# Head with selected first tiles; six small groups joined in twos, and plain groups of three tiles between the first four joined pairs

## The chip, the core and the metric

The kernel runs on one core of a Trainium2 chip. The metric is the device time of one execution in microseconds (us). The engines are TensorE (PE, its weight loads PEld), VectorE (DVE), ScalarE (ACT), GpSimd (POOL) and SyncE (SP), which only issues DMAs here. ACT and POOL issue some DMAs too.

## The reference

```python
d, batch, out_dim = (64, 512, 512)
pw = x[:, pairs[:, 0]] * x[:, pairs[:, 1]]                                # 2016 pairs
tp = x[:, trips[:, 0]] * x[:, trips[:, 1]] * x[:, trips[:, 2]]            # 41664 triples
feats = jnp.concatenate([x, pw, tp], axis=1)
h = feats @ W + b                                                         # W: 43744 x 512, float32
mu = jnp.mean(h, axis=-1, keepdims=True)
var = jnp.var(h, axis=-1, keepdims=True)
y = jax.nn.relu((h - mu) * jax.lax.rsqrt(var + 1e-5) * gamma + beta)
```

## The kernel before, in words

**The work in groups.** The triples (i, j, k) with the first index i form group i: their part of h is x_i times (products of the pairs behind i) @ (their rows of W). The pair products are one list shared by all groups, transposed (feature down the partitions, batch along the row), and cut from its end into 16 tiles of 128 pairs: tile 1 holds the last pairs, tile 16 the first pairs and some of the 64 plain features. A group with n tiles uses tiles 1 to n. Group -1 is the pair features themselves (16 tiles, scale 1). What does not fill a tile goes to 36 "packs" at the end.

**A product.** The numbers are float32, and TensorE takes them as `fp32r`. Each operand is therefore split in two, hi and lo: ACT casts (`w_hi`, L786; `a_hi`, L750) and DVE subtracts (`w_lo`, L815; `a_lo`, L808). `three` (L899 to L901) does hi·hi, lo·hi and hi·lo, each a matmul of a 128x128 tile by 128x512. One tile for the whole batch is 12 matmuls. A *unit* is what ACT and DVE split in one go: a single tile (12 matmuls), or one or two tiles of a product of a joined pair (6 matmuls for each).

**Plain groups** (`plain_group`) run tile after tile into four PSUM banks. Then DVE adds x_i times the banks to `acc` (a *drain*, L842), four of them for the group, in the DVE's program behind the split of the unit two further on (`DRAIN_LEAD`).

**Joined pairs** (`JOINED`). Two groups i and k are computed together for their common chunks (a chunk is two tiles; `_c` chunks, at most 6) in seven products P1 to P7 where eight would be needed otherwise, each into two banks: P1, P5, P2, P6, P3, P7, E (extra tiles of group i alone), P4. This takes sums and differences of pair tiles (`K` and `S` operands, POOL L703 to L708, by `sums_of`), of weights (DVE, *adds* T1 to T4, L832), and 14 drains for a pair.

**Order.** There is no scheduler: the lists `UNITS`, `LOADS`, `DRAINS`, `ADDS` and `BUILD_AT` are made by the code above `build`, and each engine runs its own list in order. `HEAD` comes first: before, nine parts of groups that stand alone (the tiles above `CAP` = 12 and the like, from tile 16 down, 16 units), then fifteen plain groups (39 down to 24, 49 units); 65 units in all. Then 13 joined pairs, (20, 27) first, then the packs.

**The pair tiles** are built by gathering rows of `x_t` into `left` and `right` by many DMAs (L610 and L635 on SP; L765, L768 on ACT), multiplying on POOL (L693, `multiply`), casting on ACT and subtracting on DVE (`BUILD_AT` says before which unit; ACT is two units ahead, `ACT_LEAD`). POOL stores each product to `p_list` (L677). DVE's split at unit 2 also waits for the input `x`, the bias, and for `scales_ready`, which POOL gives by the memset at L723.

**Loads.** Weights of the head are loaded by ACT's queue (`load_head`, L761), those of joined pairs by SP's (`load`, L591), where all gathers of the 16 tiles stand ahead of them.

## Time and profile before

| | us |
|---|---|
| median of 3 runs | 902.31 (900.37 to 902.6) |
| the profiled execution | 902.17 |
| its span, first to last instruction | 900.4 |
| PE busy | 859.6 (95%) |
| DVE busy | 710.8 (79%) |
| ACT busy | 314.2 (35%) |
| POOL busy | 128.1 (14%) |
| mean granted TensorE clock | 0.992 |

"Busy" is the time in which an engine has an instruction under way; the rest is idle, and a wait is put down to what released it. Matmuls overlap in the records, so the distance from start to start is their price, not the recorded length. The chain that ended last consists of PE for 87% of the span and of DVE for 7%.

### The profile page before, as it was taken

What the parts mean: (1) busy time and instruction counts of PE and PEld (TensorE: products, weight loads), DVE (VectorE), ACT (ScalarE), POOL (GpSimd) and SP (SyncE); (2) the same over time, 40 slices, a digit from 0 to 9 for tenths busy, and PEclk for the clock granted to TensorE, in tenths of its full rate; (3) what the DMA queues carried; (4) which work ended last, traced back from release to release, by engine and by line L of the source; (5) the groups of instructions that cost most, each with busy time, mean ns of one, the idle gap of its engine ahead of it and who ended that gap; (6) DMA issues with size and microseconds to landing.
All of it is one profiled execution on the core that took longest, in us unless ns stands there. A gap on an engine that the chain in (4) does not pass through costs nothing.

```text
span 900.4 us, 10597 instructions
## 1 busy us (share of the span) xinstructions
PE 859.6 (95%) x3762; PEld 707.6 (79%) x3762; DVE 710.8 (79%) x808; ACT 314.2 (35%) x376; POOL 128.1 (14%) x148
## 2 busy tenths in 40 slices
PE   1699999999999999999999999999999999999996
PEld 1487788888888888888887878888888888888885
DVE  1389976538899989888989999998988988965426
ACT  2133223313233433343333333433333335444321
POOL 2605332000000000000514050320503200000000
PEclk9799999999999999999999999999999999999999
DMA  9656544215032423426683673937539271459801
GB/s 222 207 170 200 175 163 162 67 42 198 13 117 83 153 88 112 134 89 211 218 257 130 240 215 121 324 117 253 167 121 311 91 264 71 130 171 251 215 1 48
DMA packets 75363, 142.22 MB, mean 158 GB/s; under 512 B 9597, under 2 KB 9597, under 8 KB 75309
## 3 DMA queue, kind: packets, MB, share of 16 engines
...
## 4 chain that ended last, share of the span: by engine, by line
PE 87%; DVE 7%; issue 3%; SPq 1%; POOL 1%; DMA 1%; ACT 0%; DVEq 0%; POOLq 0%
PE psum L899 29%; PE psum L900 29%; PE psum L901 29%; DVE acc L842 2%; DVE w_lo L815 2%; DVE w_raw L832 1%; SPq L610 1%; DMA right<-x_t 1%; DVE a_lo L808 1%; POOL prod L693 0%; SPq L635 0%; POOL p_list L677 0%; ACT w_hi L786 0%; DVE prod L891 0%; POOL sums L703 0%
## 5 line engine op out<-in xcount | busy, mean ns | idle before, releaser
L899 PE MATMUL psum<-w_hi,a_hi 128*128 128x512 f32 x1254 | 490.9, 391 | 33.5 <-DVE w_lo L815 33.4
L900 PE MATMUL psum<-w_lo,a_hi 128*128 128x512 f32 x1254 | 489.2, 390 | 0.0
L901 PE MATMUL psum<-w_hi,a_lo 128*128 128x512 f32 x1254 | 489.1, 390 | 0.0
L786 ACT CAST w_hi<-w_raw 128x1024 fp32r<-128x1024 f32 (+2 forms) x331 | 278.2, 859 | 537.3 <-PE psum L901 223.2
L815 DVE TENSOR_TENSOR w_lo<-w_raw,w_hi 128x1024 fp32r<-128x1024 f32 (+2 forms) x331 | 343.9, 1061 | 54.6 <-ACT w_hi L786 53.6
L899 PEld LDWEIGHTS psum<-w_hi,a_hi 128*128 128x128 f32 x1254 | 236.3, 188 | 86.9 <-DVE w_lo L815 37.7
L901 PEld LDWEIGHTS psum<-w_hi,a_lo 128*128 128x128 f32 x1254 | 236.2, 188 | 49.5
L900 PEld LDWEIGHTS psum<-w_lo,a_hi 128*128 128x128 f32 x1254 | 236.3, 188 | 48.6
L842 DVE SCALAR_TENSOR_TENSOR acc<-psum,scale,acc 128x512 f32<-128x512 f32 x274 | 190.8, 745 | 98.5 <-PE psum L901 98.3
L832 DVE TENSOR_TENSOR w_raw<-w_raw 128x1024 f32<-128x1024 f32 (+1 forms) x124 | 150.7, 1215 | 0.7 <-DMA w_raw<-w 0.6
L693 POOL TENSOR_TENSOR prod<-left,right 128x512 f32<-128x512 f32 (+1 forms) x52 | 73.8, 1425 | 492.0 <-DMA right<-p_list 467.9
L808 DVE TENSOR_TENSOR a_lo<-prod,a_hi 128x1024 fp32r<-128x1024 f32 (+1 forms) x10 | 10.4, 1042 | 23.2 <-POOL scale L723 13.2
L677 POOL DMA_DIRECT2D q_list<-prod x36 | 20.9, 580 | 10.7 <-POOL prod L693 10.1
L703 POOL TENSOR_TENSOR sums<-prod 128x256 f32<-128x256 f32 x6 | 7.2, 1199 | 72.1 <-DVE a_lo L808 72.1
L750 ACT CAST a_hi<-prod 128x1024 fp32r<-128x1024 f32 (+1 forms) x10 | 8.7, 875 | 11.1 <-POOL prod L693 11.1
L808 DVE TENSOR_TENSOR a_lo<-left,a_hi 128x1024 fp32r<-128x1024 f32 (+2 forms) x11 | 12.3, 1122 | 0.0
L750 ACT CAST a_hi<-left 128x1024 fp32r<-128x1024 f32 (+2 forms) x11 | 10.6, 968 | 0.0
L808 DVE TENSOR_TENSOR a_lo<-right,a_hi 128x1024 fp32r<-128x1024 f32 x8 | 9.8, 1220 | 0.0
L879 DVE TENSOR_TENSOR acc<-psum,acc 128x512 f32<-128x512 f32 x4 | 2.7, 687 | 8.4 <-PE psum L901 8.4
L750 ACT CAST a_hi<-sums 128x1024 fp32r<-128x1024 f32 x6 | 6.3, 1049 | 8.2 <-POOL sums L708 8.2
L677 POOL DMA_DIRECT2D p_list<-prod x16 | 9.1, 569 | 0.0
L750 ACT CAST a_hi<-right 128x1024 fp32r<-128x1024 f32 x8 | 8.4, 1047 | 0.0
...
## 6 DMA issues: line engine op xcount, KB each, us to landing
...
q_list<-prod POOLq DMA_DIRECT2D x35, 256.0 KB, 3.5
w_raw<-w ACTq DMA_DIRECT2D x10, 512.0 KB, 4.4
left<-q_list SPq DMA_DIRECT2D x9, 512.0 KB, 6.3
p_list<-prod POOLq DMA_DIRECT2D x16, 256.0 KB, 2.9
```

Source lines behind the costliest of these rows:

```text
L610: sp.dma_start(dst, src).then_inc(gathered[f % GATHER], 16)
L677: pool.dma_start(dst, src).then_inc(p_stored[s], 16)
L693: nc.gpsimd.tensor_tensor(prod[0:rows, prod_slot(f), :], left[0:rows, s, :], right[0:rows, s, :], ALU.mult).then_inc(prod_ready, 1)
L750: last = nc.scalar.copy(hi, src)
L786: nc.scalar.copy(w_hi[0:rows, unit.ring:unit.ring + unit.width, :], w_raw[0:rows, unit.raw:unit.raw + unit.width, :]).then_inc(hi_ready, 1)
L808: last = nc.vector.tensor_tensor(lo, src, hi.bitcast(F32), ALU.subtract)
L815: nc.vector.tensor_tensor(w_lo[0:rows, unit.ring:unit.ring + unit.width, :], w_raw[0:rows, unit.raw:unit.raw + unit.width, :], w_hi[0:rows ...
L832: nc.vector.tensor_tensor(to, first, second, ALU.subtract).then_inc(t_ready, 1)
L842: nc.vector.scalar_tensor_tensor(out=acc[:, at.m, :], in0=psum[:, at.bank, :], scalar=scale[:, at.m, at.column:at.column + 1], in1=acc[:, ...
L899: nc.tensor.matmul(psum[:, bank, :], hi, wh, start=start, stop=False, skip_group_check=True)
L900: nc.tensor.matmul(psum[:, bank, :], hi, wl, start=False, stop=False, skip_group_check=True)
L901: return nc.tensor.matmul(psum[:, bank, :], lo, wh, start=False, stop=stop, skip_group_check=True)
```

## The change

**Selected first tiles.** Tiles 1 and 2 of the pair list are no longer gathered. A new input `sel` (64 x 512, ones and zeros) and `x_t` are loaded into two free weight slots, and four matmuls on TensorE (plain float32, 64 rows) pick the left and right factors of both tiles into PSUM banks 4 to 7. ACT copies the right factor out, DVE multiplies, casts and subtracts (`build_first`).

**The head** begins with five plain groups of two tiles and group 31 (units 0 to 12, tiles 1 to 3 only), then the parts that stand alone (tiles 16 to 13): 26 units. Tiles 3 and 4 are gathered first, then 16 to 13, then 5 to 12. `BUILD_AT` is new: S1 before unit 4, K2 at 6, S2 at 8, T16 to T13 at 9 to 12, then K3 to K5 up to unit 25, S5, K6 and S6 in the second, third and fourth joined pair.

**Joined:** (26, 30), (25, 29), (24, 28) stand ahead of (20, 27), each two chunks and one extra tile; (10, 9) and (8, 7) are turned to (9, 10) and (7, 8). **Between:** behind the first three pairs stand the plain groups 34, 33, 32 (three tiles each), behind the fourth tile 11 of group 8, all loaded by SP. In all 328 units instead of 331, 3726 matmuls of lines L959 to L961 instead of 3762, 288 drains instead of 278, 136 adds instead of 124.

POOL's memset for `scales_ready` (L759 in the new file) now comes first; the sixteen scale columns (L768) come behind tiles 3 and 4.

```diff
+def selections():
+    sel = np.zeros((D, SELECTED * 2 * P), np.float32)
+    for f in range(SELECTED):
+        for p0, rows, j, k in pair_runs(PT - 1 - f):
+            for r in range(rows):
+                sel[j, f * 2 * P + p0 + r] = 1.0
+                sel[k + r, f * 2 * P + P + p0 + r] = 1.0
...
-JOINED = [(20, 27), (19, 23), (18, 22), (13, 17), (12, 16), (14, 21), (11, 15),
-          (10, 9), (8, 7), (6, 5), (4, 3), (2, 1), (0, -1)]
+JOINED = [(26, 30), (25, 29), (24, 28), (20, 27), (19, 23), (18, 22), (13, 17), (12, 16), (14, 21), (11, 15),
+          (9, 10), (7, 8),
+          (6, 5), (4, 3), (2, 1), (0, -1)]
...
-HEAD = [(g, ALONE[g], tiles_of(g)) for g in (-1, *range(GROUPS)) if g in ALONE and ALONE[g] <= tiles_of(g)]
-HEAD[:2] = [(-1, PT - 1, PT), HEAD[1], (-1, ALONE[-1], PT - 2)]
+BETWEEN = dict(enumerate(SMALL[5:8] + [h for h in _alone if h[1] <= CAP]))
+HEAD = SMALL[:5] + SMALL[8:] + [h for h in _alone if h[1] > CAP]
...
+    if _q in BETWEEN:
+        _g, _lo, _hi = BETWEEN[_q]
+        _slots = [CHUNKS * n + 2 for n in range(_hi - _lo + 1)] if _lo == 1 else [RAW - 1]
+        plain_group(len(HEAD) + _q, _g, _lo, _hi, _slots, 4)
...
-CHUNK_ORDER = [8, 7, 6, 1, 2, 3, 4, 5]
+CHUNK_ORDER = [1, 2, 8, 7, 3, 4, 5, 6]
...
+            sp.dma_start(x_at, x_t).then_inc(start_in[0], 16)
...
+            act.dma_start(sel_at, sel).then_inc(start_in[1], 16)
...
+                if u < SELECTED:
+                    act.wait_ge(selected, u + 1)
+                    nc.scalar.copy(right[:, u, :], psum[:, SELECT_BANK + 2 * u + 1, :]).then_inc(factor_copied, 1)
...
+            def build_first(f):
+                dve.wait_ge(factor_copied, f + 1)
+                to = prod[:, prod_slot(f), :]
+                nc.vector.tensor_tensor(to, psum[:, SELECT_BANK + 2 * f, :], right[:, f, :], ALU.mult).then_inc(first_prod, 1)
+                dve.wait_ge(first_prod, f + 1)
+                hi, lo = tile_place(f + 1)
+                src = to.rearrange("p (v b) -> p v b", v=2)
+                nc.vector.tensor_copy(hi, src).then_inc(first_hi, 1)
+                dve.wait_ge(first_hi, f + 1)
+                nc.vector.tensor_tensor(lo, src, hi.bitcast(F32), ALU.subtract).then_inc(a_ready, 1)
...
+            pe.wait_ge(start_in[0], 16)
+            pe.wait_ge(start_in[1], 16)
+            for c in range(2 * SELECTED):
+                last = nc.tensor.matmul(psum[:, SELECT_BANK + c, :], w_raw[0:D, 2 * CHUNKS - 1, c * P:(c + 1) * P], x_at, start=True, stop=True)
+                if c % 2:
+                    last.then_inc(selected, 1)
```

ACT at the start of the program, before: the right factors of two tiles are loaded, and the first cast is of a product (`a_hi<-prod`) that POOL made.

```order
L761 DMA w_raw<-w 128x2x512
L765 DMA right<-x_t 63x512
L765 DMA right<-x_t 33x512
L761 DMA w_raw<-w 128x3x512
L768 DMA right<-x_t 16x512
L768 DMA right<-x_t 13x512
L768 DMA right<-x_t 48x512
L768 DMA right<-x_t 13x512
L768 DMA right<-x_t 32x512
L768 DMA right<-x_t 6x512
L750 ACT_TABLE_LOAD
L750 CAST a_hi<-prod 128x512 x2
```

The same place now, from the split of unit 2 to that of unit 7: `a_hi<-prod 128x1024` is K2 (tiles 3 and 4), `a_hi<-sums` is S2, `a_hi<-prod 128x512` is tile 16. Ahead of these rows stand two DMAs, the copies of the two selected factors out of PSUM (L815), three weight loads, the splits of units 0 and 1 and S1.

```order
L826 CAST w_hi<-w_raw 128x512
L805 DMA w_raw<-w 128x2x512
L826 CAST w_hi<-w_raw 128x512
L794 CAST a_hi<-prod 128x1024
L826 CAST w_hi<-w_raw 128x512
L805 DMA w_raw<-w 128x3x512
L826 CAST w_hi<-w_raw 128x512
L794 CAST a_hi<-sums 128x1024
L826 CAST w_hi<-w_raw 128x512
L794 CAST a_hi<-prod 128x512
L805 DMA w_raw<-w 128x4x512
L826 CAST w_hi<-w_raw 128x512
```

The gathered factors have gone from ACT, and the cast of tile 16 stands ahead of the split of unit 7 (the last row), which itself needs only tile 2.

POOL, before, up to the scale columns (L723 is the memset that gives `scales_ready`).

```order
L693 TENSOR_TENSOR prod<-left,right 128x512 x4
L677 DMA p_list<-prod 128x512 x4
L693 TENSOR_TENSOR prod<-left,right 128x512 x2
L703 TENSOR_TENSOR sums<-prod 128x256
L704 TENSOR_TENSOR sums<-prod 128x256
L706 TENSOR_TENSOR sums<-sums,prod 128x256
L708 TENSOR_TENSOR sums<-prod,sums 128x256
L677 DMA p_list<-prod 128x512 x2
L723 MEMSET scale 128x4
L728 TENSOR_TENSOR scale<-scale 128x4 x13
```

And now, from the stores of tiles 1 and 2 up to the multiplication of tiles 16 to 13 (`L731 ... x4`). The memset L759 is POOL's first instruction, S1's sums are the next four.

```order
L712 DMA p_list<-prod 128x512 x2
L731 TENSOR_TENSOR prod<-left,right 128x512 x2
L744 TENSOR_TENSOR sums<-prod 128x256
L745 TENSOR_TENSOR sums<-prod 128x256
L747 TENSOR_TENSOR sums<-sums,prod 128x256
L749 TENSOR_TENSOR sums<-prod,sums 128x256
L712 DMA p_list<-prod 128x512 x2
L768 TENSOR_TENSOR scale<-scale 128x4 x16
L728 MEMSET right 32x512
L731 TENSOR_TENSOR prod<-left,right 128x512 x4
```

The memset has moved from behind six products to the front; the scale columns stand ahead of the products of tiles 16 to 13.

DVE where the first joined pair begins, before: `w_lo` is the split of a unit, `w_raw<-w_raw` an add, `acc` the drains, `a_lo<-sums` the operand S5.

```order
L808 TENSOR_TENSOR a_lo<-sums,a_hi 128x1024
L815 TENSOR_TENSOR w_lo<-w_raw,w_hi 128x512 x4
L842 SCALAR_TENSOR_TENSOR acc<-psum,scale,acc 128x512 x4
L815 TENSOR_TENSOR w_lo<-w_raw,w_hi 128x512 x5
L842 SCALAR_TENSOR_TENSOR acc<-psum,scale,acc 128x512 x4
L815 TENSOR_TENSOR w_lo<-w_raw,w_hi 128x512 x3
L832 TENSOR_TENSOR w_raw<-w_raw 128x1024
L815 TENSOR_TENSOR w_lo<-w_raw,w_hi 128x1024 x2
L832 TENSOR_TENSOR w_raw<-w_raw 128x1024
L842 SCALAR_TENSOR_TENSOR acc<-psum,scale,acc 128x512 x4
```

And now, where K5 is `a_lo<-prod`.

```order
L893 SCALAR_TENSOR_TENSOR acc<-psum,scale,acc 128x512 x4
L866 TENSOR_TENSOR w_lo<-w_raw,w_hi 128x512
L859 TENSOR_TENSOR a_lo<-prod,a_hi 128x1024
L866 TENSOR_TENSOR w_lo<-w_raw,w_hi 128x512
L883 TENSOR_TENSOR w_raw<-w_raw 128x1024
L893 SCALAR_TENSOR_TENSOR acc<-psum,scale,acc 128x512 x4
L866 TENSOR_TENSOR w_lo<-w_raw,w_hi 128x1024
L893 SCALAR_TENSOR_TENSOR acc<-psum,scale,acc 128x512 x4
L866 TENSOR_TENSOR w_lo<-w_raw,w_hi 128x1024
L883 TENSOR_TENSOR w_raw<-w_raw 128x1024
L893 SCALAR_TENSOR_TENSOR acc<-psum,scale,acc 128x512 x4
L866 TENSOR_TENSOR w_lo<-w_raw,w_hi 128x1024
```

Before, thirteen splits of one tile and three sets of four drains stood around the first add; now four sets of four drains, K5 and two adds stand among five splits.

## Rows read from the trace of the kernel before

**Rows 1.** Page, part 1: engine, busy us (share of span), instructions.
```profile
PE 859.6 (95%) x3762; PEld 707.6 (79%) x3762; DVE 710.8 (79%) x808; ACT 314.2 (35%) x376; POOL 128.1 (14%) x148
```

**Rows 2.** Windows: stretch, length, busy us (instructions) of PE, PEld, DVE, ACT, POOL; clock.
```profile
60.00:120.00 60.00, 57.25 (x249) 46.10 (x248) 57.51 (x74) 16.46 (x25) 21.75 (x25) 1.00 0.57 180
...
212.95:240.15 27.20, 27.20 (x121) 22.52 (x120) 23.94 (x30) 8.40 (x10) 0.00 (x0) 1.00 0.21 71
...
400.00:500.00 100.00, 99.29 (x437) 81.38 (x436) 90.28 (x93) 36.07 (x41) 25.09 (x24) 1.00 0.63 205
...
500.00:600.00 100.00, 98.28 (x431) 80.47 (x430) 92.69 (x90) 37.93 (x41) 23.67 (x24) 1.00 0.63 203
...
893.10:900.40 7.30, 0.01 (x1) 0.00 (x0) 3.87 (x11) 1.46 (x3) 0.00 (x0) 0.70 0.19 73
```

**Rows 3.** Windows: the first twelve matmuls, and the twelve behind the long wait.
```profile
19.39:23.57 4.18, 4.18 (x12) 3.34 (x13) 1.84 (x3) 2.12 (x5) 3.20 (x5) 1.00 1.09 270
...
38.15:43.12 4.97, 4.97 (x12) 3.91 (x13) 4.44 (x8) 0.71 (x2) 3.19 (x12) 0.54 0.37 108
```

**Rows 4.** Timeline, PE: start, us, instruction, [idle before <-releaser].
```profile
19.39 0.79 PE L899 MATMUL psum<-w_hi,a_hi 128*128 128x512 f32 x1 [19.39 <-DVE w_lo L815]
...
38.15 0.79 PE L899 MATMUL psum<-w_hi,a_hi 128*128 128x512 f32 x1 [8.97 <-DVE w_lo L815]
```

**Rows 5.** Timeline, DVE, the same stretch.
```profile
36.80 0.69 DVE L808 TENSOR_TENSOR a_lo<-prod,a_hi 128x512 fp32r<-128x512 f32 x1 [13.23 <-POOL scale L723]
...
38.02 2.71 DVE L842 SCALAR_TENSOR_TENSOR acc<-psum,scale,w_raw 128x512 f32<-128x512 f32 x4
...
41.25 1.28 DVE L815 TENSOR_TENSOR w_lo<-w_raw,w_hi 128x512 fp32r<-128x512 f32 x2
```

**Rows 6.** Timeline, ACT: a cast, then two weight loads issued (ACTq).
```profile
16.66 0.62 ACT L750 CAST a_hi<-prod 128x512 fp32r<-128x512 f32 x1 [6.75 <-POOL prod L693]
16.67 1.28 ACTq L761 DMA_DIRECT2D w_raw<-w  x2
```

**Rows 7.** Timeline, POOL, up to the scale columns.
```profile
32.53 0.72 POOL L703 TENSOR_TENSOR sums<-prod 128x256 f32<-128x256 f32 x1
...
35.35 1.12 POOL L677 DMA_DIRECT2D p_list<-prod  x2
...
36.47 0.12 POOL L723 MEMSET scale<- 128x4 f32 x1
...
36.67 3.01 POOL L728 TENSOR_TENSOR scale<-scale 128x4 f32<-128x4 f32 x13
```

**Rows 8.** Timeline, SP: DMAs issued (xcount) and the time it takes.
```profile
8.95 0.39 SPq L637 DMA_DIRECT2D w_raw<-b  x1
...
20.62 5.63 SPq L610 DMA_DIRECT2D left<-x_t  x16
...
95.72 1.65 SPq L610 DMA_DIRECT2D right<-x_t  x5
```

**Rows 9.** DMA issues: KB each, median us from issue to landing.
```profile
w_raw<-w ACTq DMA_DIRECT2D x10, 512.0 KB, 4.4
...
out<-right SPq DMA_DIRECT2D x2, 256.0 KB, 2.0
...
w_raw<-b SPq DMA_DIRECT2D x1, 256.0 KB, 7.9
```

**Rows 10.** Lines by form, DVE, 212.95 to 300: xcount | busy us, mean ns.
```profile
L842 DVE SCALAR_TENSOR_TENSOR acc<-psum,scale,acc 128x512 f32<-128x512 f32 x44 | 30.9, 746 | 11.9 <-PE psum L901 11.8
```

**Rows 11.** Timeline, DVE, inside a joined pair, POOL idle.
```profile
309.68 1.22 DVE L815 TENSOR_TENSOR w_lo<-w_raw,w_hi 128x1024 fp32r<-128x1024 f32 x1
310.81 1.22 DVE L832 TENSOR_TENSOR w_raw<-w_raw 128x1024 f32<-128x1024 f32 x1
```

**Rows 12.** Timeline, DVE and POOL, inside a later joined pair, POOL multiplying.
```profile
477.47 2.31 DVE L815 TENSOR_TENSOR w_lo<-w_raw,w_hi 128x1024 fp32r<-128x1024 f32 x1
...
477.35 1.34 POOL L693 TENSOR_TENSOR prod<-left,right 128x512 f32<-128x512 f32 x1
```

More of the change, by code:

```diff
@@ L234, in plain_group @@
         _slot_lo[s] = u + 1
-    return u, first, i
+    for m in range(BT):
+        add_drain(u, first + m, m, ONE if i < 0 else i)
 _regions = {"B11": 0, "B12": CHUNKS, "B21": 2 * CHUNKS, "B22": 3 * CHUNKS}
@@ L551, in build @@
         _sum = [0] * GATHER
-        for f in range(PT + PACKS):
+        for f in range(SELECTED, PT + PACKS):
             _sum[f % GATHER] += 16 * (len(gather_left(f)) + len(gather_right(f)))
```

127 lines of the change are left out of this document (72 added, 55 removed).

## The prediction

> **What bounds the kernel.** The page's first part: PE is busy for 95% of the span, DVE for 79% [rows 1]. To see whether PE is at its pace, take a stretch without a wait: the first joined pair, 120 matmuls, takes 27.20 us, so a matmul costs 0.2267 us [rows 2]. 3762 of them are 852.8 us. PE starts at 19.39 [rows 4] and its last matmul ends at 893.1, where a tail of 7.3 us begins [rows 2]. 893.1 - 19.4 - 852.8 = 20.9 us are waits and slow clock behind the start. They lie at four places. (a) PE stands for 9.0 us until 38.15 [rows 4]. It is put down to DVE, and DVE itself was idle for 13.23 us, released by POOL's scale line [rows 5]: the memset of 0.12 us that stood behind the products and sums [rows 7]. (b) The granted clock: the first twelve matmuls take 4.18 us and the twelve behind the wait 4.97, with 0.54 granted, where 2.72 is the full pace [rows 3]; 1.5 and 2.25 us. (c) From 60 to 120, 249 matmuls instead of 265, 3.6 us, with DVE busy for 57.5 of 60: here DVE is the bound [rows 2]. (d) The rest, about 4.2 us, from 400 to 600, where the counts are 437 and 431 [rows 2]. So the sum is: start, matmuls at 0.2267, what is waited, tail.
>
> **What the change takes from TensorE.** Six plain groups (27 tiles, 324 matmuls) become three joined pairs of 84 + 12: 288. That is 36 matmuls, 8.2 us; 3726 x 0.2267 = 844.6. Turning (10, 9) and (8, 7) changes no count.
>
> **The start.** PE waits for x_t and `sel`, 128 KB each, issued first on two queues at 0.75. Landing: 2.0 us for 256 KB in the quiet tail, 4.4 for 512 KB, 7.9 for the bias in the crowded start [rows 9]. I take 2.8, as both are ahead of the crowd: 3.5. The selection matmuls are plain float32, a form with no row here. From below it is a matmul of the clock at rest, 4.97/12 = 0.41; from above I take what this kernel pays for a product at full precision, three such: 1.24. I choose the upper, since the operands are not split: two matmuls, 2.5 us, 6.0. Then ACT: copy 0.62, three weight loads issued at 0.64 each, split of unit 0 0.62 [rows 6]: 9.2. DVE meanwhile multiplies (0.75, as a drain reads PSUM [rows 10]), casts and subtracts (0.69 each [rows 5]), done by 8.9. The split on DVE, 0.69, gives 9.9 for unit 0 instead of 19.4: 9.5 us gained. The clock is partly up by then; 1.0 us is left of the 1.5.
>
> For the selection matmul, a row for float32 is lacking, and the Trainium skill ("FP8 and Floating Point Precision", TensorE Precision Notes) says that true FP32 takes four passes through the array. By that, as an estimate, it would be 1.66 us each at the rested clock, the start 0.8 us later and the kernel at 879.
>
> **The wait on POOL goes, another comes.** (a) and its cold clock, 9.0 + 2.25, are gone, since the memset stands first. What is late next? Follow tile 16. ACT must cast it ahead of the split of unit 7, which needs only tile 2. POOL makes it last of a chain. SP issues 29 DMAs at 0.36 [rows 8] before x and bias: about 12.2; they land 2.0 to 7.9 later [rows 9], I take 17.2. At unit 2 DVE waits for them, splits unit 3 (0.6), drains four times (2.7) and ends S1 (1.13): 21.7. POOL then forms S2's sums (2.83), stores two (1.12), adds sixteen scale columns at 0.23 (3.7) [rows 7], clears a few rows (0.5) and multiplies (1.3) [rows 12]: 31.1. ACT casts, issues a load and splits unit 7 (0.62 + 0.64 + 0.62), DVE 0.69: 33.7. PE, at 9.9 + 1.0 + 7 x 2.72, wants unit 7 at 29.9. So it waits 3.8 us. From below 0 (x and bias land early, PE starts later); from above 6.5 (they land after 7.9 us). Only ACT's place in line makes this wait.
>
> **The entry into the joined pairs.** DVE's own pace, from start to start: 1.13 for a split or an add of two tiles [rows 11], 0.68 for a drain and 0.62 for one tile [rows 5]. From the start of unit 22 on PE to that of unit 30 DVE has one set of four drains and the split of unit 24 (2.7 + 0.6), and then K5, the adds T1, T2 and T3, the splits of 26 to 30 (9 x 1.13), the split of 25 (0.6), three sets of four drains (8.1) and two of two (2.7): 24.9 us in all, where PE takes 8 x 2.72 = 21.8. DVE cannot run ahead, since it drains only what PE has finished. So 3.2 us are waited. POOL is forming S5 and multiplying for K6 at about this time. In the later pairs a split beside a POOL multiplication took 2.31 instead of 1.22 [rows 11, 12]; one such meeting adds 1.1. I take 4.3, with 0 and 8 as ends.
>
> A rule of the Trainium skill speaks here ("SBUF — State Buffer", Who interferes with whom): a DVE instruction with two SBUF inputs contends with a GpSimd instruction that reads SBUF. The trace agrees, 2.31 against 1.22, while drains with one input in PSUM keep their 0.746. Taken in full it is the third rival below.
>
> **The rest.** A joined pair and its plain group are 132 matmuls, 29.9 us; DVE has 11 x 1.13 + 4 x 0.62 + 18 x 0.68 = 27.2, with an operand S5 or S6 28.3. That fits, so this is hidden; without the plain group between it would not be (22.6 + 1.1 against 21.8). Uneven places inside: 1.2 us in all. The first pair of 120 matmuls shows 23.94 us of DVE in 27.20 and no wait [rows 2]. Loads: the pairs' stand on SP behind 90 DMAs of the last eight gathers, 32 us from about 31, so free by 64, and are wanted by 80; 0. (d) stays at 4.2: the same pairs meet the same POOL work. Tail the same.
>
> **Sum.** 9.9 + 844.6 + 1.0 + 3.8 + 4.3 + 1.2 + 4.2 + 7.3 = 876.3, and 1.8 us lie around the span (902.17 - 900.4): 878.1. Against the profiled 902.17, which is 0.1 from the median, that is -8.2, -9.5 and -6.4: about 24 us or 2.7%.
>
> **Rivals.**
> 1. *No new wait in the head.* x and bias land within 2 us and unit 7 is not held; half of the entry's wait is hidden by tiles split ahead. 878 - 3.8 - 2 = 872. For it: the queues hold less at the start than before. Against: POOL's chain alone gives 2.3 us even without the landing.
> 2. *The start is crowded.* x_t and `sel` take as the bias, 7.9, so +5 at the start, of which the wait for unit 7 takes back 3; and tiles 3 and 4, gathered in the same crowd, are late for K2, +4: 884. For it: the bias's 7.9 us [rows 9]. Against: it stood behind thirty other DMAs, and these two stand first.
> 3. *DVE becomes the bound in the pairs.* Four multiplications and two sets of four sums fall into units 26 to 60; at 1.1 and 0.5 us each 8.4 us, which the spare of 1.6 us a pair can't take: 885. For: rows 12. Against: sums are short, and meet a drain as often as a split.
> 4. *Slower: the pairs' weights come late.* Before, SP ended its last gather at 97.4 [rows 8]. If the chain of gather, product and operand still paces it so, the first pair's weights land at 101.8, and P1 starts at 103.5 instead of 85: +18.5, and 2.25 for the clock, 899. From gathers that end after 101 the kernel is slower than before. For: every gather waits for the product four before it, and products for operands. Against: these operands now stand before units 16 to 23 instead of 28 to 53.
>
> **Chances.** Forecast 0.51 (874 to 882), rivals 0.17, 0.13, 0.13 and 0.06. The range 870 to 889 leaves out half of the fourth and the far ends. A change under 0.3% (2.7 us) can't be told from none; only the fourth rival gets there, about two thirds of it beyond: faster 0.94, same 0.02, slower 0.04.
>
> **What would show it.** In the profile after: 3726 matmuls of the three lines and a pace of 0.2267; PE's first split product near 9.9 (over 13: the start was wrong); no wait on the scale memset; PE's longest wait behind the start at unit 7, near 30 to 34, with DVE's split waiting for ACT and ACT for `prod` of POOL (none there: rival 1); DVE at nine tenths or more from 74 to 101 with PE short of about 14 to 19 matmuls there; splits of two tiles at 1.22 us on the mean between 100 and 200 (over 1.4: rival 3); SP's first pair load issued by 80 (else rival 4). Wrong altogether if the pace of a matmul differs, or if PE waits anywhere in 100 to 400 for more than 3 us.

## The result and the profile after

| | before | after |
|---|---|---|
| median of 4 runs each | 901.34 us | 890.72 us (890.28 to 891.91) |
| the profiled execution | 902.17 | 890.28 |
| its span | 900.4 | 888.5 |

The ratio is 0.9885, with a 95% interval of 0.9864 to 0.9905: 10.6 us faster. The direction was right, the size was not. The forecast was 878, the range 870 to 889, and 24 us of gain.

First the page of the changed kernel, its line on the engines (busy us, share, instructions), which answers to [rows 1]:

```profile
PE 861.9 (97%) x3734; PEld 703.1 (79%) x3734; DVE 744.1 (84%) x832; ACT 321.7 (36%) x374; POOL 129.4 (15%) x149
```

Then its windows (stretch, length, busy us and instructions of PE, PEld, DVE, ACT and POOL, granted clock, DMA share, GB/s), to set against [rows 2] and [rows 3]. The lines from 11.27, 16.48 and 38.50 on hold twelve matmuls each and the wait behind them, where full pace is 2.72 us; the one from 32.17 on holds unit 6 and the wait ahead of unit 7; 74 to 105 is the entry into the joined pairs.

```profile
11.27:16.48 5.21, 5.21 (x13) 4.11 (x13) 3.36 (x4) 1.10 (x2) 3.63 (x4) 1.00 1.11 303
16.48:21.16 4.68, 2.93 (x14) 2.07 (x12) 2.70 (x2) 2.67 (x4) 4.05 (x5) 1.00 0.97 241
32.17:38.50 6.33, 2.88 (x13) 2.06 (x11) 1.85 (x2) 2.85 (x5) 6.25 (x15) 1.00 0.32 108
38.50:42.87 4.37, 3.02 (x12) 2.17 (x12) 4.37 (x7) 1.81 (x4) 3.23 (x5) 1.00 1.03 313
60.00:120.00 60.00, 54.54 (x226) 42.81 (x225) 56.35 (x65) 17.69 (x24) 15.96 (x18) 0.97 0.48 154
74.00:105.00 31.00, 26.29 (x110) 20.16 (x110) 29.73 (x36) 8.69 (x11) 6.78 (x8) 1.00 0.59 196
400.00:500.00 100.00, 98.75 (x435) 81.11 (x434) 92.38 (x91) 35.44 (x39) 23.70 (x24) 1.00 0.66 216
500.00:600.00 100.00, 99.19 (x438) 81.64 (x437) 90.90 (x88) 37.46 (x40) 24.55 (x24) 1.00 0.60 191
881.20:888.50 7.30, 0.04 (x1) 0.00 (x0) 3.90 (x11) 1.46 (x3) 0.00 (x0) 0.65 0.19 72
```

DVE has risen from 79% to 84%. Unit 0 takes 5.21 us, 0.43 a matmul, as at half clock. The clock's column reads 1.00 there, but the trace has its first record of the clock at 16.4 us; ahead of that the pace must be read instead. From 400 to 600 PE stands a little better than before (435 and 438 matmuls against 437 and 431), and the tail is again 7.3 us. From 60 to 120 it is 226 matmuls, where before it was 249: the stretch where DVE was the bound before is worse now. From 74 to 105 PE gets 110 matmuls, where 31 us hold 137.

Now the timeline of the changed kernel (start, us, engine, instruction, idle before and its releaser): PE, ACT, DVE and POOL one below the other, to set against [rows 4] to [rows 7]. The last two lines of DVE and the last of POOL belong to the entry, the line of 24.26 is operand S1.

```profile
4.18 7.16 PE L952 MATMUL psum<-w_raw 64*128 64x512 f32 x8 [4.18 <-DMA w_raw<-sel]
11.27 0.79 PE L959 MATMUL psum<-w_hi,a_hi 128*128 128x512 f32 x1
...
38.50 0.50 PE L959 MATMUL psum<-w_hi,a_hi 128*128 128x512 f32 x1 [3.45 <-DVE w_lo L866]
...
35.48 0.62 ACT L794 CAST a_hi<-prod 128x512 fp32r<-128x512 f32 x1 [4.38 <-POOL prod L731]
...
10.38 0.68 DVE L866 TENSOR_TENSOR w_lo<-w_raw,w_hi 128x512 fp32r<-128x512 f32 x1
...
18.46 3.24 DVE L866 TENSOR_TENSOR w_lo<-w_raw,w_hi 128x512 fp32r<-128x512 f32 x2 [3.03 <-ACT w_hi L826]
...
24.26 1.21 DVE L859 TENSOR_TENSOR a_lo<-sums,a_hi 128x1024 fp32r<-128x1024 f32 x1
...
82.57 2.73 DVE L893 SCALAR_TENSOR_TENSOR acc<-psum,scale,acc 128x512 f32<-128x512 f32 x4 [0.38 <-PE psum L961]
85.21 3.95 DVE L866 TENSOR_TENSOR w_lo<-w_raw,w_hi 128x512 fp32r<-128x512 f32 x1
...
18.02 2.52 POOL L731 TENSOR_TENSOR prod<-left,right 128x512 f32<-128x512 f32 x2
...
30.57 3.07 POOL L768 TENSOR_TENSOR scale<-scale 128x4 f32<-128x4 f32 x16
...
34.16 5.44 POOL L731 TENSOR_TENSOR prod<-left,right 128x512 f32<-128x512 f32 x4
...
86.07 2.53 POOL L731 TENSOR_TENSOR prod<-left,right 128x512 f32<-128x512 f32 x2
```

The first split product starts at 11.27 instead of 19.39. There is no wait for the scale memset. PE waits 3.45 us at 38.50, that is, ahead of unit 7, and ACT's cast of `prod` at 35.48 was released by POOL, whose sixteen sums of scale columns (30.57) stand ahead of its four products (34.16): the wait that the prediction worked out, in its place and nearly its size. What was not expected is the line of 18.46: two splits of one tile take 3.24 us instead of 1.28, while POOL multiplies from 18.02 on.

At the entry the split that begins at 85.21 takes 3.95 us where one tile takes 0.68, and ends at 89.16, half a us after POOL's two multiplications (86.07 + 2.53 = 88.60). It begins 0.86 us ahead of the first of them, while POOL is still issuing the stores of its products.

The kernel before had the same meeting twice, in the stretch that the prediction put down to DVE's sum of work ([rows 2], 60 to 120). These are DVE's and POOL's lines of its timeline there:

```profile
86.35 4.43 DVE L815 TENSOR_TENSOR w_lo<-w_raw,w_hi 128x512 fp32r<-128x512 f32 x2
...
103.62 4.09 DVE L815 TENSOR_TENSOR w_lo<-w_raw,w_hi 128x512 fp32r<-128x512 f32 x2
...
87.68 2.54 POOL L693 TENSOR_TENSOR prod<-left,right 128x512 f32<-128x512 f32 x2
...
104.61 2.54 POOL L693 TENSOR_TENSOR prod<-left,right 128x512 f32<-128x512 f32 x2
```

Two splits of one tile take 1.28 us elsewhere [rows 5], so each meeting held DVE for about 3 us (4.43 - 1.28 and 4.09 - 1.28), and DVE's 57.5 busy us of 60 hold these 6 us of standing still. Behind them PE waited 0.78 us until 95.20 and 0.32 until 112.14.

The terms of the sum against the trace after. Each wait and each loss by the clock is the time between the first matmuls of neighbouring units, less the unit's matmuls at 0.2267 us:

| term | forecast | after |
|---|---|---|
| start of the first split product | 9.9 | 11.3 |
| 3726 matmuls at 0.2267 | 844.6 | 844.6 |
| clock at unit 0 | 1.0 | 2.5 |
| unit 1 | 0 | 2.0 |
| the wait for tile 16 (units 6 to 8) | 3.8 | 5.4 |
| units 14 to 19 | 0 | 1.2 |
| entry (units 23 to 28) | 4.3 | 7.8 |
| inside the first pairs | 1.2 | 3.0 |
| pairs from 400 to 530 | 4.2 | 3.2 |
| tail | 7.3 | 7.3 |
| span | 876.3 | 888.3 (measured 888.5) |

### The profile page after: what moved, and what is told of

It is laid out like the page before. It is cut to its first block, busy times and chain, and to the rows that moved or that the text cites. A ratio compares the mean times of both kernels' runs of the same rounds, so it can differ in the third digit from the quotient of the medians.

```text
span 888.5 us, 10553 instructions
## 1 busy us (share of the span) xinstructions
PE 861.9 (97%) x3734; PEld 703.1 (79%) x3734; DVE 744.1 (84%) x832; ACT 321.7 (36%) x374; POOL 129.4 (15%) x149
## 4 chain that ended last, share of the span: by engine, by line
PE 81%; DVE 10%; issue 4%; POOL 2%; DMA 1%; SPq 1%; ACT 0%; DVEq 0%; ACTq 0%; POOLq 0%
PE psum L959 27%; PE psum L961 27%; PE psum L960 27%; DVE acc L893 4%; DVE w_lo L866 3%; DVE w_raw L883 2%; DMA right<-x_t 1%; SPq L643 1%; PE psum L952 1%; DVE a_lo L859 0%; DMA w_raw<-sel 0%; ACT w_hi L826 0%; POOL sums L744 0%; POOL prod L731 0%; POOL scale L768 0%
## 5 line engine op out<-in xcount | busy, mean ns | idle before, releaser
L959 PE MATMUL psum<-w_hi,a_hi 128*128 128x512 f32 x1242 | 487.2, 392 | 15.2 <-DVE w_lo L866 13.4
L961 PE MATMUL psum<-w_hi,a_lo 128*128 128x512 f32 x1242 | 484.9, 390 | 0.0
L826 ACT CAST w_hi<-w_raw 128x1024 fp32r<-128x1024 f32 (+1 forms) x328 | 285.3, 888 | 505.4 <-DVE w_raw L883 279.2
L866 DVE TENSOR_TENSOR w_lo<-w_raw,w_hi 128x1024 fp32r<-128x1024 f32 (+1 forms) x328 | 353.1, 1093 | 52.6 <-ACT w_hi L826 51.6
L959 PEld LDWEIGHTS psum<-w_hi,a_hi 128*128 128x128 f32 x1242 | 234.2, 189 | 73.2 <-DVE w_lo L866 22.4
L961 PEld LDWEIGHTS psum<-w_hi,a_lo 128*128 128x128 f32 x1242 | 234.1, 188 | 49.0
L893 DVE SCALAR_TENSOR_TENSOR acc<-psum,scale,acc 128x512 f32<-128x512 f32 x284 | 198.3, 743 | 68.6 <-PE psum L961 68.5
L883 DVE TENSOR_TENSOR w_raw<-w_raw 128x1024 f32<-128x1024 f32 (+1 forms) x136 | 167.4, 1231 | 0.9 <-DMA w_raw<-w 0.4
L731 POOL TENSOR_TENSOR prod<-left,right 128x512 f32<-128x512 f32 (+1 forms) x50 | 71.6, 1438 | 468.9 <-DMA right<-p_list 458.7
L794 ACT CAST a_hi<-prod 128x1024 fp32r<-128x1024 f32 (+1 forms) x9 | 7.7, 858 | 15.4 <-POOL prod L731 15.2
L952 PE MATMUL psum<-w_raw 64*128 64x512 f32 x8 | 7.2, 1071 | 4.2 <-DMA w_raw<-sel 4.2
L794 ACT CAST a_hi<-left 128x1024 fp32r<-128x1024 f32 (+2 forms) x11 | 10.6, 969 | 0.0
L859 DVE TENSOR_TENSOR a_lo<-right,a_hi 128x1024 fp32r<-128x1024 f32 x8 | 9.7, 1218 | 0.0
```

Of the source, the lines that this page charges most:

```text
L731: nc.gpsimd.tensor_tensor(prod[0:rows, prod_slot(f), :], left[0:rows, s, :], right[0:rows, s, :], ALU.mult).then_inc(prod_ready, 1)
L794: last = nc.scalar.copy(hi, src)
L826: nc.scalar.copy(w_hi[0:rows, unit.ring:unit.ring + unit.width, :], w_raw[0:rows, unit.raw:unit.raw + unit.width, :]).then_inc(hi_ready, 1)
L859: last = nc.vector.tensor_tensor(lo, src, hi.bitcast(F32), ALU.subtract)
L866: nc.vector.tensor_tensor(w_lo[0:rows, unit.ring:unit.ring + unit.width, :], w_raw[0:rows, unit.raw:unit.raw + unit.width, :], w_hi[0:rows ...
L883: nc.vector.tensor_tensor(to, first, second, ALU.subtract).then_inc(t_ready, 1)
```

## The experiments

The theory after the result (theory A in the texts on record): three things were too small or missing in the sum, the DVE splits shut out by POOL's multiplications, the clock, and the sum of DVE's work at the entry. "The changed kernel" is the kernel after.

| run | median us | against the changed kernel |
|---|---|---|
| scale columns late | 888.57 | -2.2 |
| no new joins, weights late | 906.76 | +16.0 |
| products held | 888.04 | -2.7 |
| matmuls ahead of the selection | 892.25 | +1.5 |
| selected head only | 893.48 | +2.8 |
| tiles 16 to 13 later too | 888.37 | -2.4 |
| entry eased, three edits | 884.12 | -6.6 |
| all edits | 883.72 | -7.0 |
| twelve POOL multiplications more | 895.04 | +4.3 |
| K5 and single tiles moved, products not held | 887.79 | -2.9 |
| entry eased, tiles and scale columns late | 883.47 | -7.3 |
| entry eased, matmuls ahead | 884.88 | -5.8 |

Each median is of four executions. They lie within 2 us of each other in about half of the kernels, and up to 6.4 apart in those that change the head (all edits: 878.36 to 884.79), so differences under 2 us are not read. The kernel before, timed beside each set of runs, stood at 900.8 to 901.3.

Where a run gains or loses is read from its trace: the start (us) of the 1st matmul of the products, and of those with 12, 96, 276, 348 and 3700 ahead of them. From 12 to 96 are units 1 to 7, from 96 to 276 units 8 to 22, from 276 to 348 units 23 to 28, where 72 matmuls at pace are 16.3 us. The last column is when the clock's record falls to half ahead of the tail; each such stretch lasts 3.4 us where no other length stands. (The two runs without the new joins have other units.)

| profiled run | 0 | 12 | 96 | 276 | 348 | 276 to 348 | 3700 | half clock from |
|---|---|---|---|---|---|---|---|---|
| the changed kernel | 11.3 | 16.5 | 42.9 | 85.1 | 109.2 | 24.1 | 875.1 | 105.1 |
| scale columns late | 11.2 | 16.2 | 41.3 | 82.8 | 105.3 | 22.5 | 874.8 | 22.7, 521.0 |
| products held | 11.3 | 15.9 | 43.8 | 86.2 | 106.9 | 20.7 | 873.3 | 21.9, 39.0, 103.8 |
| matmuls ahead | 9.7 | 13.1 | 41.2 | 82.6 | 106.6 | 24.0 | 873.5 | 35.0 (6.8), 103.3 |
| tiles 16 to 13 later too | 11.2 | 16.4 | 38.9 | 82.7 | 105.2 | 22.5 | 872.3 | none |
| entry eased | 11.2 | 15.4 | 43.7 | 85.7 | 103.0 | 17.3 | 869.6 | 20.7 |
| all edits | 10.5 | 13.9 | 39.9 | 83.6 | 100.8 | 17.2 | 867.9 | 19.7 |
| K5 and single tiles moved | 11.2 | 16.4 | 43.7 | 85.0 | 105.3 | 20.3 | 872.1 | 37.1 (6.8) |
| entry eased, tiles and columns late | 11.2 | 15.7 | 41.1 | 85.2 | 102.4 | 17.2 | 869.2 | 21.5 |
| entry eased, matmuls ahead | 11.9 | 17.1 | 43.5 | 84.6 | 101.9 | 17.3 | 869.0 | none |

### Is it the port? Twelve multiplications more

```diff
+            pool.wait_ge(a_ready, BUILT["S", 6])
+            pool.wait_ge(w_used, PAIR_FIRST[6])
+            for n in range(12):
+                nc.gpsimd.tensor_tensor(sums[:, 0:2, :].rearrange("p h b -> p (h b)"), prod[:, 0, :], prod[:, 1, :], ALU.mult).then_inc(s_ready, 1)
+                pool.wait_ge(s_ready, 4 * CHUNKS + n + 1)
```

> The changed kernel with twelve more POOL multiplications of 128x512 whose result nobody reads, begun when unit 99 is done, near 286 us, in joined pair (13, 17), where POOL is idle and PE waits for nothing in the changed kernel. Theory A (a POOL multiplication shuts out DVE's splits and adds for its whole length, not its drains): splits and adds of two tiles there take 2.3 instead of 1.2 us, ten or so of them, DVE's spare of 2 us in 20 is used up, and the kernel is 5 to 9 us slower than the changed one, 896 to 899. Rival (the long split at 85 us was no matter of the port): no wait, 890 to 891.

Measured: 895.04 us, 4.3 slower, a little under the 5 to 9 that the port was to cost, and well outside the rival. POOL's timeline in this run:

```profile
286.51 26.99 POOL L779 TENSOR_TENSOR sums<-prod 128x512 f32<-128x512 f32 x12 [137.79 <-PE psum L966]
```

DVE's groups by line and form from 286 to 308 (xcount | busy us, mean ns | idle before) in this run:

```profile
L871 DVE TENSOR_TENSOR w_lo<-w_raw,w_hi 128x1024 fp32r<-128x1024 f32 x8 | 13.9, 1761 | 0.0
L888 DVE TENSOR_TENSOR w_raw<-w_raw 128x1024 f32<-128x1024 f32 x3 | 6.9, 2307 | 0.0
L898 DVE SCALAR_TENSOR_TENSOR acc<-psum,scale,acc 128x512 f32<-128x512 f32 x6 | 4.2, 737 | 0.0
```

And the same groups in the changed kernel:

```profile
L866 DVE TENSOR_TENSOR w_lo<-w_raw,w_hi 128x1024 fp32r<-128x1024 f32 x9 | 10.7, 1217 | 0.2 <-ACT w_hi L826 0.2
L883 DVE TENSOR_TENSOR w_raw<-w_raw 128x1024 f32<-128x1024 f32 x6 | 7.3, 1218 | 0.0
L893 DVE SCALAR_TENSOR_TENSOR acc<-psum,scale,acc 128x512 f32<-128x512 f32 x6 | 4.2, 744 | 0.0
```

Nothing waits for these multiplications, and each of them only for the one before it, yet DVE's adds go from 1218 to 2307 ns and its splits to 1761 on the mean, while the drains, which read PSUM, stay at 737. The multiplications suffer too: twelve take 26.99 us, 2.25 each, where two in a row took 2.53 us at 86.07. Here the two engines take turns, one instruction each. PE, which waits for nothing from 280 to 320 in the changed kernel, now waits four times for splits, 3.4 us in all. The matmul with 720 ahead starts at 195.1 as in the changed kernel, the one with 1800 ahead at 446.9 against 441.9: the time is lost in that stretch. This is what the Trainium skill says ("SBUF — State Buffer", Who interferes with whom): two SBUF inputs on DVE and a GpSimd instruction that reads SBUF shut each other out for a whole instruction. The trace agrees.

How many multiplications a waiting split lets pass is not the same everywhere. In the changed kernel the splits of 18.46, 60.70, 71.40 and 85.21 each came free 0.6 us after the second of two multiplications, while the one of 36.65, beside four of them, let one pass (1.80 us). Which of the two comes about is not shown by any run, nor why the split of 85.21, which began first, was held at all: by the trace's times it would have ended at about 85.9, ahead of the multiplication at 86.07.

### The entry: products held, operands moved

Held alone:

```diff
-                        pool.wait_ge(a_ready, BUILT["first", 2] if c == 1 else BUILT["T", 2 * c - 1] if c > CHUNKS else BUILT["K", c])
+                        pool.wait_ge(a_ready, BUILT["S", 5] if c == 4 else BUILT["first", 2] if c == 1 else BUILT["T", 2 * c - 1] if c > CHUNKS else BUILT["K", c])
```

> The changed kernel with one edit: POOL forms the products of tiles 7 and 8 (chunk 4) as before, but those of the chunk whose place chunk 4 holds (tiles 11 and 12) only when operand S5 is ready, so that they do not fall into the entry of the joined pairs. In the changed kernel a split of one tile there took 3.95 us instead of 0.68 beside two multiplications. Theory A (the shared port): the split goes back to 0.7 us, the entry's waits (units 23 to 28, 7.8 us) fall to about 3 to 4 and the clock does not drop: 4 to 5 us faster, about 886. Rival (DVE simply has too much to do there, 24.9 us of work in 21.8): 1 us faster at most.

DVE's timeline in this run, to set against the lines of 82.57 and 85.21 of the changed kernel:

```profile
83.73 2.73 DVE L893 SCALAR_TENSOR_TENSOR acc<-psum,scale,acc 128x512 f32<-128x512 f32 x4 [0.38 <-PE psum L961]
86.37 0.68 DVE L866 TENSOR_TENSOR w_lo<-w_raw,w_hi 128x512 fp32r<-128x512 f32 x1
86.97 1.22 DVE L859 TENSOR_TENSOR a_lo<-prod,a_hi 128x1024 fp32r<-128x1024 f32 x1
```

The same split, behind the same drains, takes 0.68 us again, and matmuls 276 to 348 take 20.7 us instead of 24.1: 3.4 gone. The stores of the last two products still stand beside the split (from 86.11 on), so it was the multiplications that held it and not the stores. The kernel gains 2.7, less than the 4 to 5 expected, and the clock falls at the entry all the same; this profile had lost 1.1 us by matmul 276, with two stretches at half clock in the head that the changed kernel's had not. What is left at the entry, 20.7 against 16.3, is neither the port nor its consequence: unit 27 costs 2.4 us over its pace and unit 28 1.6, with the clock at half from 103.8.

All three edits, where K5 stands before unit 33 and the two groups of a single tile lie apart:

```diff
-HEAD = SMALL[:5] + SMALL[8:] + [h for h in _alone if h[1] > CAP]
+_big = [h for h in _alone if h[1] > CAP]
+HEAD = SMALL[:5] + SMALL[8:] + [_big[0], _big[4], _big[1], _big[5], _big[2], _big[3]]
...
-            ("K", 3): 16, ("S", 3): 18, ("K", 4): 21, ("S", 4): 23, ("K", 5): 25,
+            ("K", 3): 16, ("S", 3): 18, ("K", 4): 21, ("S", 4): 23, ("K", 5): 33,
```

> The changed kernel with three edits at the entry of the joined pairs: the products of tiles 11 and 12 held back until S5 is ready, operand K5 built before unit 33 instead of 25, and the two groups of a single tile (3 and 4) moved apart, behind the parts of groups -1 and 0, so that two-tile groups stand last in the head. DVE's work from unit 22 to 30 falls from 24.9 to 21.0 us, where PE takes 21.8. Theory A (DVE's sum and the port make the entry's 7.8 us): waits of units 22 to 30 below 1 us and no clock drop, 7 us faster than the changed kernel: 883 to 884. Rival: the add T2 and its weights' landing hold the pair: unit 27's 2.4 us stay, 886 to 887.

The window of the entry in this run:

```profile
74.00:105.00 31.00, 30.28 (x131) 24.02 (x130) 30.10 (x41) 7.35 (x9) 4.25 (x6) 1.00 0.54 190
```

131 matmuls instead of 110 in the same 31 us, units 23 to 28 in 17.3 us, no fall of the clock there, and 884.12 us: 6.6 faster. Unit 27 keeps 0.7 us, so the rival of T2 and its weights is out.

K5 and the single tiles moved as in this diff, without the hold:

> Only two of the three edits at the entry: K5 before unit 33 and the single-tile groups moved apart; the products of tiles 11 and 12 fall into the entry as in the changed kernel. Theory A (two causes that add up: the port 2.7 us by the run that held the products, the sum of DVE's work 4): 886 to 887. Rival: with DVE less loaded the blocked split costs nothing: 884, as with all three edits.

887.79, 0.8 over the theory's range and 3.8 over the rival. Units 23 to 28 take 20.3 us, 3.8 less; the hold alone took off 3.4, both together 6.8. The two causes add up nearly (7.2); in the medians 2.9 and 2.7 make 5.6 of the 6.6. Here DVE still spent 4.42 us on two splits of one tile at 86.81, where two take 1.3: with less to do it was blocked all the same.

### What the joins are worth

The first attempt took the three joins out and left the rest.

```diff
-JOINED = [(26, 30), (25, 29), (24, 28), (20, 27), (19, 23), (18, 22), (13, 17), (12, 16), (14, 21), (11, 15),
+JOINED = [(20, 27), (19, 23), (18, 22), (13, 17), (12, 16), (14, 21), (11, 15),
...
-HEAD = SMALL[:5] + SMALL[8:] + [h for h in _alone if h[1] > CAP]
+HEAD = SMALL[:5] + SMALL[8:9] + [h for h in _alone if h[1] > CAP]
...
+HEAD += SMALL[9:]
```

> The changed kernel without the three new joined pairs: groups 30, 29, 28, 26, 25, 24 stand as plain groups at the end of the head (36 matmuls more), the plain groups between stand behind the first three of the old pairs. Theory A: joining earns 8.2 us of matmuls and pays 4.5 us at the entry (the clock drop and what DVE lacks) and 2.4 us in the pairs, so this kernel is only 1 to 2 us slower than the changed one, about 892. Rival: the joins earn their full 8.2 us and all loss lies in the head: 898 to 899. Second rival: the joined stretch costs as much as it saves or more: 890 or below.

906.76, outside every theory. ACT's timeline gives the reason:

```profile
202.82 1.57 ACT L827 CAST w_hi<-w_raw 128x1024 fp32r<-128x1024 f32 x2 [14.21 <-DMA w_raw<-w]
```

ACT waited 14.21 us for weights: the pairs' weights need slots that the last plain groups still hold. From matmul 720 to 1200 PE loses 17.3 us. It says nothing of the joins. The second attempt gives the head's weights other slots, and puts the plain groups from between into the head as well (S5, K6 and S6 are built before units 41, 46 and 51 in both attempts):

```diff
-    _s0 = CHUNKS * (_n % 4)
+    _s0 = CHUNKS * ((_n + 3) % 4)
...
-    _shift = 3 * (_q % 2) if _c == 2 else 0
+    _shift = 3 * (1 - _q % 2) if _c == 2 else 0
```

> The selected first tiles and the new head alone: no new joined pair and no plain group between pairs; groups 34 to 32, 30 to 28, 26 to 24 and tile 11 of group 8 stand in the head, whose weights go to slots that the first joined pair, (20, 27), leaves free. 3762 matmuls. Theory A: the head's start costs what it costs in the changed kernel, and the three joins, which save 36 matmuls (8.2 us), give back 7 us in waits of DVE at their entry and inside; so this kernel takes 890, within 1.5 us of the changed one. Rival: the joins earn their 8.2 us and the gain is missing in the head alone: 897 to 899.

The same window in this run:

```profile
74.00:105.00 31.00, 29.74 (x129) 23.69 (x128) 28.04 (x37) 7.80 (x13) 6.78 (x8) 1.00 0.51 170
```

893.48, between the theory's 890 and the rival's 897 to 899. The head alone brings 7.9 of the 10.6 us, and the joins, which save 8.2 us of matmuls, bring 2.8: 5.4 are given back. Theory A had 7 given back, the rival none. The window shows where most of it goes: 129 matmuls against 110 in the 31 us of the entry, 4.3 us.

### The head: the chain over POOL, and the clock

POOL's sums of scale columns behind its four products instead of ahead of them:

```diff
-            for q, (i, k) in enumerate(JOINED):
-                i, k = (ONE if g < 0 else g for g in (i, k))
-                nc.gpsimd.tensor_tensor(scale[:, :, SUM[q]:SUM[q] + 1], scale[:, :, i:i + 1], scale[:, :, k:k + 1],
-                                        ALU.add).then_inc(scales_ready, 1)
             for f in range(4, 8):
                 multiply(f)
             for f in range(4, 8):
                 store(f)
+            for q, (i, k) in enumerate(JOINED):
+                i, k = (ONE if g < 0 else g for g in (i, k))
+                nc.gpsimd.tensor_tensor(scale[:, :, SUM[q]:SUM[q] + 1], scale[:, :, i:i + 1], scale[:, :, k:k + 1],
+                                        ALU.add).then_inc(scales_ready, 1)
```

> The changed kernel with one edit: POOL adds the sixteen scale columns behind the products and stores of tiles 16 to 13 instead of ahead of them. Theory A (POOL's chain holds unit 7: in the changed kernel PE waits 3.4 us there and the twelve matmuls behind it take 4.37 us): tile 16's product ends 3.6 us earlier, the wait at unit 7 falls below 0.5 us and the whole is 4 to 5 us faster than the changed kernel, about 886. Rival: what is late there is DVE's drains and operand S2, or the port it shares with POOL's multiplications; then the wait only moves to units 8 to 10 and the time stays within 1 us, 890.

Windows of this run, the first eight units and a part of them:

```profile
11.25:41.31 30.06, 26.41 (x97) 20.48 (x96) 24.33 (x27) 11.63 (x18) 23.21 (x26) 0.94 1.01 282
22.70:26.00 3.30, 3.30 (x10) 2.52 (x9) 3.30 (x6) 0.13 (x1) 0.41 (x1) 0.50 1.04 305
```

Its timeline of DVE and POOL:

```profile
31.19 2.31 DVE L859 TENSOR_TENSOR a_lo<-prod,a_hi 128x1024 fp32r<-128x1024 f32 x1
33.43 3.46 DVE L866 TENSOR_TENSOR w_lo<-w_raw,w_hi 128x512 fp32r<-128x512 f32 x2
...
31.14 6.91 POOL L731 TENSOR_TENSOR prod<-left,right 128x512 f32<-128x512 f32 x4
```

Its waits of PE (us in total, times, the longest):

```profile
PE psum L959 <- DVE w_lo L866: 11.2, 12, 2.1
```

The wait of 3.4 us is gone; the longest is now 2.1. But the first eight units take 30.06 us instead of 31.60, and the kernel gains 2.2, not 4 to 5. Two things stand behind it. POOL's four products now fall beside K2's subtraction (2.31 us) and two splits (3.46), and each product takes 1.7 us on the mean. And in this run the clock was at half from 22.6 to 26.0, which costs 3.4 x (1 - 0.2267/0.427) = 1.6 us. Later it is 3.9 us ahead at matmul 348, of which 1.6 are a clock that did not fall at the entry, 3 at 1800, and 0.3 at 3700, with another stretch at half clock from 521.0 on between (from 2100 to 2200, at pace 22.7 us, it takes 26.5, the changed kernel 23.9). The expectation had the right cause of the wait at unit 7 and no place for what comes up behind it.

Tiles 16 to 13 two units later as well:

```diff
-            ("T", PT): 9, ("T", PT - 1): 10, ("T", PT - 2): 11, ("T", PT - 3): 12,
+            ("T", PT): 11, ("T", PT - 1): 12, ("T", PT - 2): 13, ("T", PT - 3): 14,
```

> The changed kernel with POOL's scale columns late, as in the run before, and operands of tiles 16 to 13 built two units later (before units 11 to 14 instead of 9 to 12), so that ACT is not held for them at units 7 to 10. Theory A (with the POOL chain gone, what is left of the head's waits is DVE's splits that stand behind POOL's multiplications at the shared port, and the half clock that follows a wait): within 1 us of the run with late scale columns, 888. Rival: ACT's place in line is still the cause: 2 to 3 us less than it, 886.

888.37, the same as without. The head is 2.4 us further by matmul 96 (38.9 against 41.3; this run had no fall of the clock there, which is 1.6 of it) and has lost it by 276: units 8 to 22 take 43.8 us against 41.5. Unit 15 begins at 60.6 in this run and at 60.7 in the one without. These are ACT's cast for operand K3 and PE's wait ahead of unit 15, from its timelines:

```profile
53.10 1.05 ACT L794 CAST a_hi<-prod 128x1024 fp32r<-128x1024 f32 x1 [9.77 <-POOL prod L731]
...
60.62 0.50 PE L959 MATMUL psum<-w_hi,a_hi 128*128 128x512 f32 x1 [1.69 <-DVE w_lo L866]
```

And the same cast in the run with late scale columns alone:

```profile
53.13 1.05 ACT L794 CAST a_hi<-prod 128x1024 fp32r<-128x1024 f32 x1 [8.44 <-POOL prod L731]
```

POOL's products for K3 come at the same time in both runs, ACT casts the next weights only behind them, and the split for unit 15 (58.38, 2.18 us) then stands beside two multiplications. The head ran ahead into the next operand's chain.

Matmuls ahead of the selection:

```diff
+WARM = 7
...
+            nc.vector.memset(w_lo[:, RING - 1, :].bitcast(F32), 0.0).then_inc(warm_set, 1)
...
+            pe.wait_ge(warm_set, 1)
+            for _n in range(WARM):
+                nc.tensor.matmul(psum[:, 0, :], w_lo[:, RING - 1, 0:P], w_lo[:, RING - 1, :], start=True, stop=True)
```

> The changed kernel with seven matmuls of 128x128x512 on a cleared slot of w_lo while TensorE waits for the first loads; their result is overwritten. Theory A (the selection matmuls, four passes each at half clock, do not bring the clock up, full-height matmuls do): each selection matmul takes 0.85 us instead of 1.71, unit 0 starts at 9.6 instead of 11.3 and takes 2.7 instead of 5.2 us; about 4 us faster, 887. Rival: the clock is not up yet when the selection begins or falls during it: unit 0 stays at 4 to 5 us and the time stays within 1 us.

PE's timeline in this run:

```profile
1.47 3.18 PE L954 MATMUL psum<-w_lo 128*128 128x512 f32 x7 [1.47 <-DVE w_lo L901]
4.58 3.70 PE L958 MATMUL psum<-w_raw 64*128 64x512 f32 x8
9.74 0.50 PE L965 MATMUL psum<-w_hi,a_hi 128*128 128x512 f32 x1 [1.47 <-DVE w_lo L868]
...
35.92 0.80 PE L965 MATMUL psum<-w_hi,a_hi 128*128 128x512 f32 x1 [3.54 <-DVE w_lo L868]
```

A window of it behind the wait:

```profile
35.10:41.80 6.70, 5.88 (x14) 4.67 (x15) 6.69 (x10) 2.53 (x5) 4.03 (x6) 0.50 1.03 329
```

The same seven matmuls were put ahead of the kernel with the entry eased:

> The entry's three edits with seven matmuls ahead of the selection. Theory A (an earlier start is taken back at unit 7, as the tiles' chain over POOL does not start earlier than DVE's operand S1 and the landing of x and the bias allow, and the clock falls again in that longer wait): 883 to 885, no better than without. Rival: 880, as the start is 1.6 us earlier and the clock up at unit 0.

PE's timeline in that run:

```profile
1.47 3.35 PE L955 MATMUL psum<-w_lo 128*128 128x512 f32 x7 [1.47 <-DVE w_lo L902]
4.75 7.19 PE L959 MATMUL psum<-w_raw 64*128 64x512 f32 x8
11.87 0.79 PE L966 MATMUL psum<-w_hi,a_hi 128*128 128x512 f32 x1
```

In the first the selection takes 3.70 us, half of the 7.16 without them, and the first split product starts at 9.74, 1.5 us earlier. By matmul 12 it is 3.4 us ahead. Half is given back by matmul 96 (41.2 against 42.9): the wait ahead of unit 7 is 3.54 us as before, and from 35.0 the clock is at half for 6.8 us. In the second, with the same instructions ahead, the selection takes 7.19 us and the product starts at 11.87. So the clock had risen in the one by 4.3 us and in the other not before 16.9. The profiled execution of the first is its fastest too, 888.61 against 892.05 to 892.62 in the other three, which would fit a clock that seldom rises; those three have no trace. The medians, 892.25 (the theory had 887) and 884.88, show no gain. Of the last expectation the rival, 880, is out; but the theory had counted on an early start that is taken back, and here there was none.

### Together

All edits: the three of the entry, the scale columns late, tiles 16 to 13 later, and the seven matmuls ahead.

> All edits together: seven matmuls ahead of the selection, scale columns late, tiles 16 to 13 built two units later, and the three edits at the entry. Theory A: the gains add up where they lie at different places: about 7 at the entry, 1.7 to 3 in the head: 880 to 882. Rival: in the head what one edit gives, POOL's chain of sums and products takes back, as all of them hang on DVE's operand S1: no better than the entry's edits alone, 884.

The same without the seven matmuls:

> The entry's three edits, with the scale columns late and tiles 16 to 13 built two units later; no matmuls ahead of the selection. Theory A: the head's 2 us (as in the run with late scale columns) and the entry's 6.6 add up: 882. Rival: as with all edits, 884.

883.72 and 883.47. The head's edits add nothing that can be told from the 884.12 of the entry's alone: the last run is 2.6 us ahead at matmul 96 and 0.5 at 276. The last one has the ratio 0.9805 (0.9788 to 0.9822) to the kernel before, against 0.9885 of the changed kernel: it beats both, and nearly all of it is the three edits at the entry.

## Why the prediction was wrong

The start. PE's first split product came at 11.3 instead of 9.9. `x_t` and `sel` had landed by 4.18, 3.4 us after their issue (forecast 2.8), and the selection was under-priced: each of its four matmuls took 1.71 us and shows as two records, where the sum took 1.24 from three matmuls of the kernel's own kind. The four passes of the Trainium skill ("FP8 and Floating Point Precision", TensorE Precision Notes) gave 1.66; the trace agrees with that. The sum also had two of the four ahead of unit 0, by way of ACT and DVE. On PE all four stand ahead of it, 4.18 + 4 x 1.71 = 11.0, and DVE's split for unit 0 was done at 11.06 (10.38 + 0.68): the two paths end together.

The clock. "Partly up by then" was wrong. Unit 0 took 5.21 us, 2.5 over its pace, although PE had been busy for 7.1 us ahead of it; before, it was 4.18 us after 19 us of rest [rows 3]. That is 1.5 us over the forecast, and 1.6 more were lost where the clock fell at the entry, from 105.1 to 108.5. The loss at unit 0 and the one at unit 1 can't be won singly: with products held and with the entry eased, unit 0 lost 1.9 and 1.5 us, and unit 1 2.5 and 2.9, so that unit 2 began at 21.1 each time.

The wait for tile 16. Right in cause and place: the window from 32.17 to 38.50 is 6.33 us, 3.6 over its pace, against 3.8. That the size fits as well is in part luck: S1 was done at 25.5 instead of 21.7 and the products of tile 16 at 35.4 instead of 31.1, and PE wanted unit 7 at 34.9 instead of 29.9, so that two delays of 4 to 5 us cancel. Behind it 1.65 more came (4.37 - 2.72), as DVE's splits and drains for unit 8 followed late. That the wait moves rather than ends when its cause is taken away was not in the sum; the run with late scale columns shows it.

The port. This is the step that failed most. The prediction cited the rule and the trace of before showed it, but it was priced at one meeting of 1.1 us at the entry. There the multiplications come in pairs, back to back, and a split of one tile waited through both: 3.3 us more for an instruction of 0.7. The trace of before had two such meetings, 3 us each, and the prediction read the stretch around them as DVE's sum alone. At the entry the meeting was 3.4 us of PE's time, by the run that held the products. At unit 1 2.0 us were lost and at units 14 to 19 1.2; these two had no term at all, and their cause is read from the trace and not tested by a run of its own. One comparison speaks for it at units 14 to 19: with the entry eased, the splits of 60.8 and 71.5 took 2.22 and 2.61 us and these units lost 0.9; with seven matmuls ahead as well, the same splits took 1.33 and 1.53 and the units lost nothing. At unit 1 the split also began late, at 18.46, since ACT's cast for it stood behind that of S1, which waited for POOL's sums until 16.8. The third rival, which took the port in full, had the right mechanism and the wrong place: it counted four multiplications in units 26 to 60, but POOL multiplied nothing from 88.6 to 300 (and splits of two tiles took 1.22 us from 100 to 200). What the port cost lay at the entry, with its multiplications at 86.07, and at units 1 and 14.

Against the forecast's 876.3 the span was 12 us longer: 5.5 by the port (2.3 at the entry, 2.0 and 1.2 ahead of it), 3.1 by the clock, 1.4 by the start, 1.6 behind the wait for tile 16, 1.8 inside the pairs, and 1 less from 400 to 530; these make 12.4, as the rest of the entry was 0.4 cheaper.

The entry by DVE's sum. 24.9 against 21.8, 3.1 us, was worked out. With the port taken away, the entry still cost 4.4 (20.7 - 16.3), of them 1.6 under a clock fallen to half. Easing the sum as well left 1.0. So the sum named the deficit, and its consequence for the clock was missing.

Inside the pairs it was 3.0 instead of 1.2: 0.8 us in each pair, at P6 and P3, alike in the runs looked at. From 400 to 530 it was 3.2 instead of 4.2. That the pairs' weights would not be late was right: SP issued the first at 76.4 (forecast by 80), and the fourth rival is out.

What stays open: when a split waits for one multiplication and when for two, why the clock rose ahead of the selection in one run and not in the other, why a wait of PE is followed by half clock in some runs and not in others, and with it the last 2 us between the variants of the head.
